# Expert stage in turns of six slots instead of four, with one slot fewer per choice

## The chip, the cores and the metric

The kernel runs on one core of a Trainium2 chip. A core has five engines that run their own instruction streams: TensorE (PE: matmuls and transposes), VectorE (DVE), ScalarE (ACT), GpSimd (POOL) and SyncE (SP), which here issues most transfers. The metric is the device time of one execution in microseconds (us). Three runs of the kernel before took 7048.81, 7054.92 and 7059.2 us; the median is 7054.92.

## The reference

The program is a network of two graph layers and two feed-forward layers over 12500 rows of 256 features. The change touches only the last, a layer of eight experts of which each row uses two:

```python
gate_logits = x_flat @ Wg + bg + bias
topk_vals, topk_idx = jax.lax.top_k(gate_logits, TOP_K)          # TOP_K = 2 of 8 experts
topk_w = jax.nn.softmax(topk_vals, axis=-1)
combine = (jax.nn.one_hot(topk_idx, NUM_EXPERTS) * topk_w[..., None]).sum(axis=1)
h = jax.nn.relu(jnp.einsum('td,edh->teh', x_flat, W1) + b1)       # 256 -> 512
y = jnp.einsum('teh,ehd->ted', h, W2) + b2                        # 512 -> 256
out = jnp.einsum('ted,te->td', y, combine)                        # added to x
```

The kernel does not compute all eight experts for every row; it sorts the rows by their expert, once for the first choice and once for the second, and runs each row through its own two.

## The kernel before

The rows are padded to 98 tiles of 128 (NT = 98). The stages in order are: the schedule and first projection; the first edge stage; slice tokens and attention; the second projection; the second edge stage (a loop whose iteration goes through 64 steps of 128 edges, two groups of 32); `finish_and_route`, which ends the second graph layer, normalizes, chooses two experts a row and scatters each row twice into the DRAM table `routed`, into the region of its expert and choice; `plan_tiles`; and `experts`, the last.

`plan_tiles` makes, with short vector instructions, two lists: for each slot the first row of its tile in `routed` (`slot_row`) and its expert (`slot_expert`). A slot is one tile of 128 rows of one expert. Eight experts with 98 tiles of rows can fill at most 98 + 7 = 105 tiles per choice, since each expert but one can add one partly filled tile; HALF is the number of slots per choice. Slots past the last real one point to rows of padding, and are worked like the others.

`experts` goes through the 2 x HALF slots in turns of R = TURN slots. The slots of a turn are written out in the code and each has its own buffer number q; a loop (`Fori`) runs over the turns. Turns outside the loops are written out a second time: the first, the one in which the first choice ends and the second begins (`change`), and the last. For one tile:

- SP loads 128 rows of `routed` into `xs[q]` (L2117), R tiles ahead of the tile it replaces, as soon as that one's `y` is made.
- TensorE transposes it (L2163, `turn_tile`), does the hidden layer in 8 matmuls (L2174, `hidden`) and the second layer in 4 (L2184, `out_of`). In its program it does `turn_tile(tile + 2)`, `hidden(tile + 1)`, `out_of(tile)`.
- DVE copies the transposed rows out of PSUM (L2213, `xt`), copies the expert's first-layer weights and both biases to `now[q]` (L2217), and, when the second layer is done, adds the bias (L2222), saves the row numbers (L2226) and scales by the row's share (L2228, `y`). In its program it does `prepare(tile + 2)` and then `finish(tile)`, so L2213 and L2217 of one tile stand behind L2228 of the tile three before.
- ACT applies the bias and relu to the hidden layer (L2255).
- POOL adds the 128 result rows into the output in DRAM (L2134), by an indirect transfer.

Before each turn, SP reads the turn's R row numbers (L2107) and TensorE and DVE its R expert numbers (L2111) from SBUF into registers, with one read instruction and checks on each number; DVE's last turn reads R - 2, since it prepares two tiles ahead. The order of the work is the order of the code on each engine; between engines, counting semaphores set it (`now_made`, `xt_made`, `hid_made`, `y_made`, `loaded`, `scattered`). TensorE's `hidden` waits for `now_made` of its tile.

Of the kernel before, what the change touches and what calls it, by code (L numbers as in the profile page):

```python
# [17 lines left out]
NT = -(-N // P)  # L18
# [22 lines left out]
NX, FF = 8, 512  # L41
# [4 lines left out]
REG = (NT + 1) * P  # L46


TURN = 4
HALF = NT + NX  # L50
SLOTS = 2 * HALF
assert SLOTS % TURN == 0
REGIONS = 2 * NX
# [1935 lines left out]
def plan_tiles(nc, c):  # L1989
# [5 lines left out]
    with ExitStack() as ctx:  # L1995
        def sb(name, shape, dt=F32):
            return ctx.enter_context(nc.sbuf_tensor(f"pt_{name}", shape, dt))
# [11 lines left out]
        skip = sb("skip", [P, 2, NX])  # L2009
        ramp_i = sb("ramp_i", [P, HALF], I32)  # L2010
        slot = sb("slot", [P, 2, HALF])
        over = sb("over", [P, 2, HALF])
        past = sb("past", [P, 2, HALF, NX - 1])
        jump = sb("jump", [P, 2, HALF, NX - 1])
        skipped = sb("skipped", [P, 2, HALF])
# [65 lines left out]
def experts(nc, c, weights):  # L2081

    with ExitStack() as ctx:
        def sb(name, shape, dt=F32):
            return ctx.enter_context(nc.sbuf_tensor(f"ex_{name}", shape, dt))
# [3 lines left out]

        R = TURN  # L2090
        now = sb("now", [P, R, UPW])
# [250 lines left out]
```

## Time and profile before

| | |
|---|---|
| median of three runs | 7054.92 us (7048.81 to 7059.2) |
| profiled execution | 7051.65 us |
| its span | 7049.9 us |
| PE busy | 4848.3 us (69%) |
| DVE busy | 4404.0 us (62%) |
| POOL busy | 3889.1 us (55%) |
| ACT busy | 2370.1 us (34%) |
| mean granted TensorE clock | 0.71 |
| `experts`, from the first transpose to the end | 6208.66 to 7049.9 us |

Busy times are of the engine over the whole span, so they average over stages with different limits. The chain that ended last is followed back from the last instruction; it shows which engine's time the end of the program stands on. "issue" is time in which an engine waited for nothing that the profile shows, which includes register and branch instructions. One group of instructions on the page can have twice the count of the code, since one matmul of 32-bit numbers is recorded as two.

### The profile page before, as it was taken

How to read it: one execution, taken by the hardware profiler on the slowest of the kernel's cores; microseconds unless marked ns; L12 is line 12 of the kernel's file. 1: busy time of each engine (PE TensorE's matmuls, PEld its weight loads, DVE VectorE, ACT ScalarE, POOL GpSimd, SP SyncE). 2: the span in 40 equal slices, each digit the busy share in tenths (PEclk: the TensorE clock that was granted, in tenths of full speed). 3: DMA queues.
4: the chain of work that ended last, by engine and by line, in shares of the span. 5: the costliest groups of instructions: out<-in, count | busy, mean ns of one | idle time of the engine just before them, and what ended most of it. 6: DMA issues, size and time to landing. Idle time of an engine off the chain costs nothing. (4 is left out here: it accounts for less than half of the span.)

```text
span 7049.9 us, 103932 instructions
## 1 busy us (share of the span) xinstructions
PE 4848.3 (69%) x22307; PEld 3519.7 (50%) x22308; DVE 4404.0 (62%) x15874; ACT 2370.1 (34%) x5002; POOL 3889.1 (55%) x3787
## 2 busy tenths in 40 slices
PE   5577777777777558877856666666666653379999
PEld 5455555555555335545734334334334333368888
DVE  5567767767767667664556666666666666444444
ACT  4333333333333124432533323323333234322222
POOL 0677777777777210001147777777777745534444
PEclk8555555555555679997977777777777765589999
DMA  3322222222222331214533333333333336444444
GB/s 118 81 58 58 58 58 58 58 58 58 58 58 58 103 118 64 75 62 135 187 104 106 106 106 106 106 106 106 107 106 106 107 101 213 153 87 68 68 68 63
DMA packets 470390, 647.79 MB, mean 92 GB/s; under 512 B 116180, under 2 KB 355477, under 8 KB 470069
## 3 DMA queue, kind: packets, MB, share of 16 engines
q0 software_dynamic: 173680, 387.99, 23.5%
q1 hardware_dynamic: 296493, 257.73, 12.0%
q14 instruction: 181, 1.48, 0.1%
q8 instruction: 36, 0.59, 0.0%
HBM read 497.63 MB, written 147.77 MB: 92 GB/s over the span
## 5 line engine op out<-in xcount | busy, mean ns | idle before, releaser
L696 POOL DMA_INDIRECT ea_rows<-a_table,ea_src_now x1664 | 1607.5, 966 | 651.8 <-issue 468.4
L696 POOL DMA_INDIRECT eb_rows<-b_table,eb_src_now x1664 | 1601.4, 962 | 567.0 <-issue 478.3
L943 PE MATMUL bank<-ea_msg,ea_hot 128*128 128x136 f32 x3328 | 1135.9, 497 | 85.9 <-DVE ea_msg L820 83.8
L943 PE MATMUL bank<-eb_rows,eb_hot 128*128 128x257 f32 x3328 | 1069.2, 457 | 83.0 <-DVE eb_hot L824 82.0
L943 PEld LDWEIGHTS bank<-ea_msg,ea_hot 128*128 128x128 f32 x3328 | 880.8, 329 | 206.6 <-issue 104.1
L842 DVE TENSOR_TENSOR b_sums<-b_sums,bank 128x257 f32 x1664 | 704.4, 423 | 234.6 <-PE bank L943 198.3
L842 DVE TENSOR_TENSOR a_sums<-a_sums,bank 128x136 f32 x1664 | 490.6, 295 | 390.6 <-PE bank L943 345.6
L943 PEld LDWEIGHTS bank<-eb_rows,eb_hot 128*128 128x128 f32 x3328 | 583.4, 213 | 271.1 <-issue 111.5
L2134 POOL DMA_INDIRECT out<-ex_y,ex_token x212 | 350.8, 1655 | 517.8 <-DVE ex_y L2228 501.8
L824 DVE TENSOR_SCALAR eb_hot<-ramp_row,eb_place,eb_weight 128x128 f32<-128x128 f32 x1664 | 570.2, 366 | 22.7 <-ACT eb_weight L866 22.7
L1550 POOL TENSOR_TENSOR hp_x<-hp_x,hp_b_out 128x1792 f32<-128x1792 f32 x14 | 55.8, 3986 | 937.1 <-DMA hp_att_bias<-L_gnn_mag_b 681.1
L853 ACT ACTIVATE eb_away<-bank,minus_ramp 128x512 f32<-128x512 f32 x416 | 286.0, 687 | 706.2 <-PE bank L890 706.2
L820 DVE TENSOR_TENSOR ea_msg<-ea_rows,ea_weight 128x128 f32<-128x128 f32 x1664 | 447.2, 287 | 38.3 <-ACT ea_weight L866 38.3
L729 DVE TENSOR_SCALAR ea_hot<-ramp_row,ea_place 128x128 f32<-128x128 f32 x1664 | 469.6, 298 | 0.0
L2255 ACT ACTIVATE ex_hid<-bank,ex_now 128x128 f32<-128x128 f32 x848 | 242.4, 368 | 654.2 <-PE bank L2174 654.2
L853 ACT ACTIVATE ea_away<-bank,minus_ramp 128x512 f32<-128x512 f32 x416 | 285.8, 687 | 517.7 <-PE bank L890 517.7
L2174 PE MATMUL bank<-ex_xt,ex_now 128*128 128x128 f32 x3392 | 420.7, 277 | 19.0 <-issue 18.1
L2174 PEld LDWEIGHTS bank<-ex_xt,ex_now 128*128 128x128 f32 x3392 | 397.5, 193 | 30.9 <-issue 30.5
L2184 PE MATMUL bank<-b_sums,ex_hid 128*128 x1696 | 401.0, 379 | 0.0
L1798 POOL DMA_INDIRECT routed<-fr_xn,fr_place x196 | 202.8, 1035 | 244.8 <-DVE fr_place L1894 189.1
L2184 PEld LDWEIGHTS bank<-b_sums,ex_hid 128*128 128x128 f32 x1696 | 306.0, 190 | 32.9 <-issue 0.2
L897 PE MATMUL bank<-ea_dst_parts,ea_node_of 128*128 x1664 | 313.2, 207 | 13.0 <-ACT ea_node_of L855 13.0
(498 smaller groups left out, 8100.5 us busy)
## 6 DMA issues: line engine op xcount, KB each, us to landing
ex_xs<-routed SPq DMA_DIRECT2D x212, 129.5 KB, 2.0
ea_rows<-a_table,ea_src_now POOLq DMA_INDIRECT x1664
eb_rows<-b_table,eb_src_now POOLq DMA_INDIRECT x1664
swt<-st_swt SPq DMA_DIRECT2D x14, 1792.0 KB, 6.5
hp_swt<-swt SPq DMA_DIRECT2D x14, 1792.0 KB
b_table<-hp_rows SPq DMA_DIRECT2D x14, 903.0 KB, 6.3
fr_h<-b_table SPq DMA_DIRECT2D x14, 903.0 KB
x_gp<-x SPq DMA_DIRECT2D x14, 896.0 KB, 5.2
```

The lines of the kernel that those rows point to most:

```text
L696: nc.gpsimd.indirect_dma_start(rows[:, p, s, :], None, table, bass.IndirectOffsetOnAxis(ap=src_now[:, p, s:s + 1], axis=0)).then_inc(gathe ...
L729: return v.tensor_scalar(hot[:, q % 2, s, :], c.ramp_row[:, :], place[:, p, q * Q + s:q * Q + s + 1], None, ALU.is_equal)
L820: message = v.tensor_tensor(msg[:, q % 2, s, 0:HEADS * HC].rearrange("p (h c) -> p h c", h=H), rows[:, p, k, 0:HEADS * HC].rearrange("p (h ...
L824: one_hot = v.tensor_scalar(hot[:, q % 2, s, :], c.ramp_row[:, :], place[:, p, k:k + 1], weight[:, 0, k:k + 1], ALU.is_equal, ALU.mult)
L842: v.tensor_tensor(acc[:, bass.ds(n * width, width)], acc[:, bass.ds(n * width, width)], ring[s][:, 0:width], ALU.add).then_inc(added, 1)
L853: nc.scalar.activation(away[:, q % 2, :], spread_bank[q % 2][:, :], ACT.Abs, bias=c.minus_ramp[:, 0:1]).then_inc(away_made, 1)
L897: op = nc.tensor.matmul(s_bank[:, k * 3 * H:(k + 1) * 3 * H], node_of[:, q % 2, s * P:(s + 1) * P], dst_parts[:, bass.ds(n * 3 * H, 3 * H) ...
L943: nc.tensor.matmul(ring[k % Q][:, 0:width], hot[:, k // Q % 2, k % Q, :], rhs, start=True, stop=True).then_inc(summed, 1)
L2134: nc.gpsimd.indirect_dma_start(c.out, bass.IndirectOffsetOnAxis(ap=token[:, q:q + 1], axis=0), y[:, q, :], None, compute_op=ALU.add).then_ ...
L2174: op = t.matmul(c.bank[2 + q % 2][:, k * P:(k + 1) * P], now[:, q, ch * FF + k * P:ch * FF + (k + 1) * P], xt[:, q % 2, ch * P:(ch + 1) * ...
L2184: op = t.matmul(c.bank[4 + q % 2][:, 0:D], hid[:, q % 2, k * P:(k + 1) * P], weights[:, bass.ds(expert, 1), UPW + k * D:UPW + (k + 1) * D] ...
L2255: op = nc.scalar.activation(hid[:, q % 2, k * P:(k + 1) * P], c.bank[2 + q % 2][:, k * P:(k + 1) * P], ACT.Relu, bias=now[:, q, W1 + k:W1 ...
```

## The change

The turn has six slots in place of four, and with it the buffers `now`, `xs`, `token` and `y`, which have one for each slot of a turn. `xt` and `hid` keep two. The slots per choice become 105 in place of 106, 210 in all; so there are 35 turns in place of 53. The choice changes in turn 17 (105 // 6), with 3 slots of the first choice in it, where it was turn 26 with 2.

```diff
-TURN = 4
-HALF = NT + NX
+TURN = 6
+HALF = NT + NX - 1
 SLOTS = 2 * HALF
 assert SLOTS % TURN == 0
```

On DVE, at the head of the loop over turns (L2111 is the read of the expert numbers and its checks, L2213 the first instruction of work in the turn):

```order
 L2241 ISA
 L2111 TENSOR_LOAD slot_expert
-L2111 ISA x8
+L2111 ISA x12
 L2212 REGISTER_ALU
 L2213 COPY ex_xt<-bank 128x256
```

There is still one read instruction, for six numbers in place of four, and behind it stand 12 checking instructions, two for each number, where 8 stood. The body of the loop behind it has six tiles in place of four, and is run 32 times in place of 50 over the two loops.

On TensorE, ahead of the last turn, the same read and checks stand ahead of the first transposes of the turn:

```order
 L2201 COMPARE_AND_BRANCH
 L2111 TENSOR_LOAD slot_expert
-L2111 ISA x8
+L2111 ISA x12
 L2163 MATMUL bank<-ident,ex_xs 128x128 x2
 L2174 MATMUL bank<-ex_xt,ex_now 128x128 x8
```

TensorE reads all six numbers in its last turn too. On SP, where the stage begins (L2107 is the read of the row numbers, L2117 a load of rows):

```order
 L2114 UNCONDITIONAL_BRANCH
 L2107 TENSOR_LOAD slot_row
-L2107 ISA x8
+L2107 ISA x12
+L2117 ISA
+L2117 DMA ex_xs<-routed 128x259
+L2117 ISA
+L2117 DMA ex_xs<-routed 128x259
 L2117 ISA
 L2117 DMA ex_xs<-routed 128x259
```

The four more checks stand ahead of the first load, and the two more loads among the six that now fill the buffers.

## Rows read from the trace of the kernel before

**Rows 1.** The page's slices: granted TensorE clock, in tenths, 40 equal slices

```profile
PEclk8555555555555679997977777777777765589999
```

**Rows 2.** Busy table of 100 us: PE, PEld, DVE, ACT, POOL, PEclk, DMA share, GB/s

```profile
6500.00:6600.00 100.00, 97.71 (x670) 89.81 (x669) 47.89 (x127) 29.72 (x104) 43.20 (x26) 1.00 0.42 67
```

**Rows 3.** Chain of waits, 6494 to 6500: start us, us, what

```profile
6494.78 0.22 PE bank L2163 x2
6494.99 1.79 PE bank L2174 x16
6496.78 1.73 PE bank L2184 x8
6498.51 0.22 PE bank L2163 x2
6498.73 0.40 issue
6499.14 0.91 PE bank L2174 x6
```

**Rows 4.** Chain of waits over the stage: hidden layers behind boundaries

```profile
6249.93 2.02 PE bank L2174 x16
...
6608.15 2.02 PE bank L2174 x16
6623.43 2.02 PE bank L2174 x16
...
7013.04 2.02 PE bank L2174 x16
```

**Rows 5.** Timeline of DVE at that boundary: start, us, operation, [idle before]

```profile
6495.27 0.35 DVE L2228 TENSOR_SCALAR ex_y<-ex_full,ex_xs 128x256 f32<-128x256 f32 x1
6497.87 0.42 DVE L2213 COPY ex_xt<-bank 128x256 f32<-128x256 f32 x1 [2.25 <-issue]
6498.21 0.82 DVE L2217 COPY ex_now<-b_sums 128x1284 f32 x1
```

**Rows 6.** Timeline of DVE ahead of the two written-out turns: four numbers, two numbers

```profile
6619.87 0.35 DVE L2228 TENSOR_SCALAR ex_y<-ex_full,ex_xs 128x256 f32<-128x256 f32 x1
6622.16 0.42 DVE L2213 COPY ex_xt<-bank 128x256 f32<-128x256 f32 x1 [1.94 <-issue]
...
7024.76 0.35 DVE L2228 TENSOR_SCALAR ex_y<-ex_full,ex_xs 128x256 f32<-128x256 f32 x1
7026.07 0.42 DVE L2213 COPY ex_xt<-bank 128x256 f32<-128x256 f32 x1 [0.95 <-issue]
```

**Rows 7.** Chain of waits ahead of the stage's first load: SP's queue

```profile
6205.31 0.16 SPq L2107
...
6205.58 0.16 SPq L2107
```

**Rows 8.** Waits, 6400 to 7050: engine, line, waited for, total, times, longest

```profile
POOL out L2134 <- DMA out<-ex_y,ex_token: 3.0, 1, 3.0
```

**Rows 9.** Timeline of PE on entry into the second loop

```profile
6632.75 1.89 PE L2184 MATMUL bank<-b_sums,ex_hid 128*128 x8
6634.69 0.41 PE L2163 MATMUL bank<-ident,ex_xs 128*128 128x128 f32 x2
```

**Rows 10.** Busy table of the edge stage, columns as in rows 2

```profile
4817.00:4820.00 3.00, 0.41 (x4) 0.27 (x3) 1.01 (x3) 0.00 (x0) 2.39 (x3) 0.97 0.46 121
4820.00:4823.00 3.00, 0.00 (x0) 0.00 (x0) 0.00 (x0) 0.00 (x0) 2.08 (x4) 0.50 0.36 99
```

**Rows 11.** DMA queues (packets, MB, share): 6400 to 7050, then all of 4300 to 5500

```profile
q8 instruction: 1, 0.02, 0.0%
q14 instruction: 2, 0.02, 0.0%
...
q0 software_dynamic: 45444, 125.11, 38.9%
q1 hardware_dynamic: 11640, 2.19, 0.9%
```

## What I predict, and how it follows

> **What bounds the kernel now.** I read the coarse slices first: in the last quarter TensorE's granted clock is at its full level of 2.4 GHz, where most of the program runs below it [rows 1]. That quarter is the expert stage. The busy table of a stretch inside it then shows TensorE busy 97.7 of 100 us, and DVE, ACT and POOL busy less than half as much [rows 2]. So the stage is bound by TensorE, and the path to the end of the program is its tile time plus what it idles.
>
> The chain of waits across one turn boundary gives both [rows 3]. One tile is 0.22 us of transposes (L2163), 1.79 of the hidden layer (L2174) and 1.73 of the second layer (L2184): 3.73 us from 6494.78 to 6498.51, back to back. At the boundary there is one idle piece of 0.40 us ahead of L2174, and the hidden layer behind it takes 2.02 where the others take 1.79 [rows 3, 4]: 0.63 together. Turn starts on the chain confirm it: from 6249.93 to 7013.04 there are 49 turns of 15.574 us [rows 4]; four tiles are 14.92, so a boundary costs 0.65.
>
> Who ends that idle? The row calls it "issue", and the DVE rows name it. DVE finishes the last tile of a turn with L2228 at 6495.27, and its next instruction, the copy L2213, starts only at 6497.87; L2217, the weight copy, runs 6498.21 to 6499.03, and TensorE starts L2174 at 6499.14 [rows 3, 5]. That L2174 needs exactly this `now` buffer (`now_made`). Between L2228 and L2213 DVE branches, reads the turn's expert numbers into registers (L2111) and checks them. So the boundary is DVE's register work, 2.60 us from L2228 to L2213, of which about 2 us hide behind TensorE's tile and the rest is TensorE's idle time.
>
> **What the change removes.** Two tiles: 212 to 210 slots, every slot the same work: 2 x 3.73 = -7.5 us. Boundaries: 53 turns become 35. Before, 51 boundaries delay TensorE (the last, where only two numbers are read, does not). The 49 turns of rows 4 hold 763.11 - 49 x 14.92 = 32.0 us over tile time; the two boundaries ahead of them I take at 1.2 together (idle pieces somewhat shorter at the loop's entry), so 33.2 in all.
>
> **What it adds at each boundary.** The order shows the register read followed by 12 checking instructions where there were 8, on DVE, TensorE and SP alike. The trace has DVE's price at two sizes, in the two turns written out after loops. At the change of choice, with four numbers, L2228 to L2213 is 6619.87 to 6622.16, 2.29 us; in the last turn, with two numbers, 7024.76 to 7026.07, 1.31 us [rows 6]. In both, the transposes that L2213 needs had ended, so this is register work: 0.98 us for two more numbers. (Inside the loop four numbers take 2.60, so the branch is 0.31.) A turn of six reads two more than a turn of four: by these rows 2.60 becomes 3.58 and the `now` buffer comes 0.98 later.
>
> Nothing hides that: TensorE already waits at this point, and it has only the same 3.73 us of other work queued before L2174. So a boundary becomes 0.65 + 0.98 = 1.63, with an idle piece of about 1.4 us where 0.40 stands. Bounds for the added cost: below, SP's own register work on the chain before the stage's first load, where one number's pair of checks recurs every 0.27 us (6205.31 to 6205.58) [rows 7]; if only that grows, and at SP's pace, two numbers cost 0.51 to 0.54. Zero growth, the lower end, would need the read and the checks to overlap, which 1.31 against 2.29 speaks against. Above, if the whole 2.60 grew in proportion, it would be 1.30. I take 0.98, the row nearest to it in engine, instruction and place.
>
> The Trainium skill (Runtime: NRT & Kernel Launch, section "Instruction fetch mechanics") says that a register load costs about 200 ns a register even in bulk. By that figure alone, as an estimate, two registers would add 0.4 us on DVE and the sum would end at about 7050; with the checks at SP's 0.54 beside it, it would be 0.94, which agrees with the 0.98 of rows 6.
>
> After: 35 turns have 34 boundaries. 33 read six numbers: 33 x 1.63 = 53.8. The last, written out, reads R - 2 = 4 numbers: like the one written out before, where the turn took 6608.15 to 6623.43 = 15.28 [rows 4], 0.36. Sum 54.2; against 33.2 that is +21.0.
>
> **The rest.** SP's first register read stands on the path ahead of the stage's first load [rows 7]: two more numbers, +0.5. The two more loads it issues come behind those that TensorE waits for. In the planning stage the vectors shrink from 212 to 210 elements: nothing. The deeper buffers (`xs`, `y`, `token`) buy nothing: in 650 us of the stage the only wait on a transfer is one of POOL, 3.0 us [rows 8], which TensorE's rows do not show. `now` gets six buffers while its wait in L2216 still asks for tile - 4, met long before: no cost either way. POOL and SP take their register work off the path.
>
> **TensorE's own register read** grows too. It is nearly uncovered already: on entry into the second loop the transposes start at 6634.69, where the matmuls ahead of them, started at 6632.75, take 1.73 and so end at 6634.48, 0.21 late [rows 9]. With 0.98 more TensorE would be up to 1.2 late at the transposes. But this comes in the same stretch in which it afterwards waits 1.4 for DVE, so the two overlap and do not add; I put 0 on it.
>
> **Sum.** -7.5 + 21.0 + 0.5 = +14.0 us. Against the profiled execution (7051.65, its span 7049.9 and 1.75 around it) that is 7065.7. The median of the runs shown is 7054.92, 3.3 above it; on that footing 7068.9. I predict 7069.
>
> **Rivals.**
> A. DVE's added register work costs SP's price, 0.5 in place of 0.98: 33 x 0.48 = 15.8 less, net -1.8: 7053. For it: the checks are the same instructions. Against: rows 6.
> B (the other side, faster). The read and its checks take no longer for six numbers than for four, because something else in the 2.60 us is the floor: then a boundary stays at 0.65, the overhead is 33 x 0.65 + 0.4 = 21.9, 11.3 less than before, and with the two tiles -18.8, or -18.3 with SP: 7037. It decides if the growth is below 0.1 us a turn; it is faster by 0.2% below 0.13. Against: the two-number boundary.
> C. TensorE's own register read becomes the bound and adds to DVE's delay. It decides once TensorE is more than 1.4 us late at its transposes. At most another 33 x 0.98 = 32: 7101. For it: the 0.21 [rows 9]; against: a sixth and fifth tile also give its queue longer to run ahead.
> D. The clock falls in the longer idle pieces. In the edge stage, where TensorE goes idle for several us, the granted clock falls from 0.97 to 0.50, the lower level of 1.2 GHz [rows 10]. Here the idle piece is 1.4 us between 22 us of matmuls. If it fell each turn, the first hidden layer would take some 3.6 in place of 1.8: 33 x 1.8 = 60, 7129.
> E. The longer loop body no longer stays in the instruction store. The same section of the Trainium skill says that a taken branch whose target is outside the two resident pages stalls for a fetch. Against it, rows: in 650 us of the stage, some 41 loop turns, the instruction queues moved 3 packets, and in 1200 us of the edge loop, whose body of 64 steps is longer than six tiles on DVE, none [rows 11]. A fetch on each turn, at the 3.0 us for which POOL once waits for a transfer [rows 8], would be 99: 7168.
>
> **How the numbers follow.** The forecast, with its own range 7062 to 7076, 0.60. A 0.15; B 0.08; C 0.10; D and E together 0.05; the rest, 0.02, anywhere. The range 7048 to 7086 takes in the forecast, A and the lower half of C, and leaves out B, D and E and the top of C: about 2 in 10. The 0.2% that a measurement can tell from no change is 14.1 us, so the line to "slower" runs at 7069.0, right through the forecast: a little over half of its 0.60 lies above (0.33), and C, D and E add 0.15: 0.48. Faster 0.09 (B and a trace of A); within 0.2%: 0.43.
>
> **What would show it.** In the profile after: DVE's L2213 idle "issue" in the loop 3.2 us where it was 2.24; the idle piece ahead of L2174 about 1.4; a turn of six tiles 6 x 3.73 + 1.63 = 24.0 us; 210 tiles in the counts; TensorE's share in the stage about 94% in place of 97.7; the waits of the deeper buffers still absent. A turn of 23.0 shows B, 23.5 A, 25 C. A granted clock below 1.00 in the stage shows D, instruction packets by the dozen E. The forecast is wrong if the two sizes of rows 6 are not on one line, since six is beyond both.

## The result, and the profile after

The changed kernel takes 7071.64 us (median of 21 runs, 7057.7 to 7078.89), the kernel before 7057.55 in the same sessions (21 runs). The ratio is 1.0019, 95% interval 1.0012 to 1.0026: 13 us slower by the ratio and 14.1 by the medians, where 14.0 were forecast. Its profiled execution took 7064.44 with a span of 7062.7, 12.8 us above that of before.

The page of the changed kernel shows a clock like that of [rows 1] (the stage is the last five of the 40 slices, an eighth of the span, and not its last quarter, as the prediction has it) and, in the group of the hidden layer, who ends TensorE's idle time ahead of it. The fields are busy us, mean ns, idle before and its releaser; the first line is of the kernel before, the others of the changed one:

```profile
L2174 PE MATMUL bank<-ex_xt,ex_now 128*128 128x128 f32 x3392 | 420.7, 277 | 19.0 <-issue 18.1
...
PEclk8555555555555679988977777777777765599999
L2174 PE MATMUL bank<-ex_xt,ex_now 128*128 128x128 f32 x3360 | 414.9, 277 | 12.0 <-DVE ex_now L2217 11.6
```

3360 records are 16 for each of 210 tiles. TensorE's idle time ahead of the hidden layer has fallen, then, and not risen; the timeline below shows where the rest went. The busy table of the same 100 us as [rows 2] has TensorE at 95.1 where it was 97.7:

```profile
6500.00:6600.00 100.00, 95.10 (x648) 86.21 (x647) 46.17 (x123) 28.48 (x100) 42.03 (x26) 1.00 0.42 66
```

From the first transposes of the stage to the end of the span, it was 7049.9 - 6208.66 = 841.2 us before and is 7062.7 - 6209.39 = 853.3 now: +12.1. Of the two tiles come -7.5, so the boundaries cost 19.6 more, where 21.0 were forecast.

The turns are not alike, though. TensorE's timeline over two turns of the changed kernel (start us, us, operation, idle before):

```profile
6261.81 0.41 PE L2163 MATMUL bank<-ident,ex_xs 128*128 128x128 f32 x2 [0.51 <-issue]
6266.89 2.02 PE L2174 MATMUL bank<-ex_xt,ex_now 128*128 128x128 f32 x16 [0.77 <-DVE ex_now L2217]
6286.69 0.41 PE L2163 MATMUL bank<-ident,ex_xs 128*128 128x128 f32 x2 [1.10 <-issue]
6309.88 0.41 PE L2163 MATMUL bank<-ident,ex_xs 128*128 128x128 f32 x2 [0.42 <-issue]
6314.92 2.02 PE L2174 MATMUL bank<-ex_xt,ex_now 128*128 128x128 f32 x16 [0.72 <-DVE ex_now L2217]
6334.72 0.41 PE L2163 MATMUL bank<-ident,ex_xs 128*128 128x128 f32 x2 [1.11 <-issue]
```

Each L2163 with an idle piece opens a turn. In every second turn TensorE is 1.10 us late at its transposes and never waits for `now` after; in the others it is 0.42 late there (0.51 in the first one shown) and then waits 0.72 for DVE. Two turns last 6314.92 - 6266.89 = 48.03 us, 24.02 each, where 24.0 was forecast. DVE alternates too (its timeline):

```profile
6286.08 0.35 DVE L2228 TENSOR_SCALAR ex_y<-ex_full,ex_xs 128x256 f32<-128x256 f32 x1
6289.20 0.42 DVE L2213 COPY ex_xt<-bank 128x256 f32<-128x256 f32 x1 [2.77 <-issue]
...
6693.92 0.35 DVE L2228 TENSOR_SCALAR ex_y<-ex_full,ex_xs 128x256 f32<-128x256 f32 x1
6697.60 0.42 DVE L2213 COPY ex_xt<-bank 128x256 f32<-128x256 f32 x1 [3.33 <-issue]
```

L2228 to L2213 is 3.1 us in one kind of turn and 3.7 in the other, where [rows 5] has 2.60. DVE's is long where TensorE's delay is short, and the other way round. The chain of waits names the part: in a turn of the long kind it runs through DVE's queue, and the first piece of L2111, the read itself, takes 1.42 us, with six checks of 0.28 behind it (each check is two instructions, 0.19 and 0.02, with gaps).

```profile
6694.39 1.42 DVEq L2111
6695.84 0.19 DVEq L2111
6696.07 0.02 DVEq L2111
6696.12 0.19 DVEq L2111
```

If the rest is the same in the other turns, 0.8 is left for their read. The run without TensorE's checks, below, has both kinds of turn on its chain and shows it (L2115 is its number for the read): 0.81 in place of 1.42.

```profile
6699.64 1.42 DVEq L2115
...
6723.79 0.81 DVEq L2115
```

SP's queue at the start of the stage took 0.30 for four numbers in the kernel before (first line) and takes 0.74 for six, with the pairs of [rows 7] behind it, one every 0.26 us:

```profile
6204.97 0.30 SPq L2107
...
6204.73 0.74 SPq L2107
...
6205.50 0.16 SPq L2107
...
6205.77 0.15 SPq L2107
```

### The profile page after: what moved, and what is told of

It is laid out like the page before. It is cut to its first block and busy times, and to the rows that moved or that the text cites. A ratio compares the mean times of both kernels' runs of the same rounds, so it can differ in the third digit from the quotient of the medians.

```text
span 7062.7 us, 103344 instructions
## 1 busy us (share of the span) xinstructions
PE 4864.2 (69%) x22255; PEld 3519.1 (50%) x22256; DVE 4410.8 (62%) x15864; ACT 2368.7 (34%) x4994; POOL 3887.1 (55%) x3785
## 3 DMA queue, kind: packets, MB, share of 16 engines
q1 hardware_dynamic: 296205, 257.46, 12.1%
## 5 line engine op out<-in xcount | busy, mean ns | idle before, releaser
L943 PE MATMUL bank<-eb_rows,eb_hot 128*128 128x257 f32 x3328 | 1092.2, 465 | 83.0 <-DVE eb_hot L824 82.0
L2174 PE MATMUL bank<-ex_xt,ex_now 128*128 128x128 f32 x3360 | 414.9, 277 | 12.0 <-DVE ex_now L2217 11.6
L2174 PEld LDWEIGHTS bank<-ex_xt,ex_now 128*128 128x128 f32 x3360 | 393.1, 192 | 20.9 <-issue 19.4
```

The lines of the kernel that those rows point to most:

```text
L943: nc.tensor.matmul(ring[k % Q][:, 0:width], hot[:, k // Q % 2, k % Q, :], rhs, start=True, stop=True).then_inc(summed, 1)
L2174: op = t.matmul(c.bank[2 + q % 2][:, k * P:(k + 1) * P], now[:, q, ch * FF + k * P:ch * FF + (k + 1) * P], xt[:, q % 2, ch * P:(ch + 1) * ...
```

## What the experiments had to tell apart

Two things were open. Why do the reads alternate? The list of experts is of 4-byte numbers, and I take its first to stand at a multiple of 16 bytes. TensorE reads six from number 6t, so at 24t bytes, and DVE six from 6t + 2, at 24t + 8: in each turn one of the two starts at a multiple of 16 and the other 8 bytes past one, and they swap with every turn. That is theory 1. It fits the turns shown: the one that starts at 6286.69 is turn 3, in which TensorE reads from byte 72 and is 1.10 late, and DVE from byte 80 and takes 3.1. Theory 2 is that the reads disturb each other, or that the timing of one turn is carried to the next. And what bounds the boundary: DVE alone, as the prediction had it, or TensorE's own read as well?

### Every read from a multiple of 16 bytes

```diff
+c.pe_list, c.dve_list = (sb(name, [1, (SLOTS // TURN + 1) * 8], I32) ...)    # rows of 8, six used
-expert = experts_of(turn * R, R, mybir.EngineType.PE)
+expert = own_list(c.pe_list, turn, R, mybir.EngineType.PE)                     # from turn * 8
-ahead = experts_of(turn * R + 2, R - 2 if final else R, mybir.EngineType.DVE)
+ahead = own_list(c.dve_list, turn, R - 2 if final else R, mybir.EngineType.DVE)
```

(`plan_tiles` fills the two lists with three more copies.)

> The six-slot kernel with the expert numbers of each turn stored once more for TensorE and once for DVE, each turn's six in a row of eight numbers (32 bytes), so that every read starts at a multiple of 16 bytes. Theory 1, the start address sets the time of the register read: six numbers from a multiple of 16 take about 0.7 us on DVE in every turn, the alternation of long and short turns is gone, DVE's L2228 to L2213 is 3.09 us in every turn, a turn is 22.40 + 0.40 + 0.49 + 0.23 = 23.5 us in place of 24.0, and the whole 16 us shorter than the six-slot kernel, about level with the kernel before (ratio 0.9997). Theory 2, the alternation comes from the two engines reading the same partition at about the same time or from the timing of one turn carried into the next: the turns still alternate, 48.0 us for two, ratio 1.002.

Measured: ratio 0.9998 (0.9989 to 1.0008). TensorE's timeline has the same small delay in each turn; the first line to the last is 23.53 us:

```profile
6704.93 0.41 PE L2172 MATMUL bank<-ident,ex_xs 128*128 128x128 f32 x2 [0.42 <-issue]
...
6708.88 0.38 PE L2172 MATMUL bank<-ident,ex_xs 128*128 128x128 f32 x2
6709.35 2.02 PE L2183 MATMUL bank<-ex_xt,ex_now 128*128 128x128 f32 x16
...
6728.46 0.41 PE L2172 MATMUL bank<-ident,ex_xs 128*128 128x128 f32 x2 [0.42 <-issue]
```

(L2172 is this kernel's number for the transposes.) DVE's L2228 to L2213 is 6705.00 to 6708.09, 3.09 us, in each. The timeline marks no wait for `now`, but there is one: this L2183, the hidden layer behind the boundary, starts 0.47 us after the transposes ahead of it, where 0.22 is the rule, and takes 2.02. So the boundary is 23.53 - 22.40 = 1.13 us, just what DVE's short read was expected to cost (0.40 + 0.49 + 0.23), and more than TensorE's own 0.42 + 0.37. The reads come from other lists now, but each engine still reads six numbers at the same place of its program, and the alternation and 0.5 us a turn are gone.

### Every read 8 bytes past it

The same rows, shifted by two numbers, so that this run differs from the last one by the addresses alone.

> The same as the run before it, but each row of eight is shifted by two numbers, so that every read starts 8 bytes past a multiple of 16. Theory 1: the read of six numbers takes about 1.4 us in every turn on DVE and TensorE is 1.1 us late at its transposes in every turn; L2228 to L2213 is 3.70 us; every turn takes 22.40 + 1.50 + 0.23 = 24.1 us with no alternation; whole 4 us above the six-slot kernel, ratio to before 1.0025. Theory 2: alternating turns, two in 48.0 us, ratio 1.002.

Measured: ratio 1.0028 (1.0017 to 1.0040). TensorE's timeline:

```profile
6710.48 0.41 PE L2172 MATMUL bank<-ident,ex_xs 128*128 128x128 f32 x2 [1.09 <-issue]
6734.62 0.41 PE L2172 MATMUL bank<-ident,ex_xs 128*128 128x128 f32 x2 [1.08 <-issue]
```

24.14 us a turn, no alternation, and DVE at 3.71 us. Theory 2 falls: both engines read at the same places of the program in all three kernels, and only the start address decides.

This run also has reads off a multiple of 16 in the turns written out after loops, as the kernel before does in [rows 6]: four numbers in its last turn, 2.31 us from L2228 to L2213 (7048.04 to 7050.35), and six in the turn in which the choice changes, 3.31 us (L2237 and L2222 are its numbers for the two):

```profile
6637.92 0.35 DVE L2237 TENSOR_SCALAR ex_y<-ex_full,ex_xs 128x256 f32<-128x256 f32 x1
6641.23 0.42 DVE L2222 COPY ex_xt<-bank 128x256 f32<-128x256 f32 x1 [2.96 <-issue]
```

With 1.31 for two, that is a straight line of 1.0 us for two numbers, as long as the reads start off a multiple of 16.

### Without the range checks

```diff
-... engines=[engine], min_val=0, max_val=NX - 1)[1]
+... engines=[engine], min_val=0, max_val=NX - 1, skip_runtime_bounds_check_because="...")[1]
```

and the same for SP's rows, with six slots and with four.

> The six-slot kernel without the range checks behind the register reads of TensorE, DVE and SP (two instructions for each number). Theory 1, the register work of DVE and TensorE is the whole boundary: six numbers lose 6 x 0.28 = 1.66 us on DVE, L2228 to L2213 falls to 1.4 and 2.0 us, under what hides behind one tile, so TensorE does not idle at all, a turn is 22.4 us, and the whole is 34 x 1.6 = 54 us plus 1.6 at the start shorter than the six-slot kernel: ratio to before about 0.994. Rival, most of the boundary is the branch or the start of a new turn on TensorE itself: the idle pieces stay above 0.5 us and the ratio above 0.999.

> The four-slot kernel without the range checks. Theory 1: L2228 to L2213 falls from 2.60 to 1.50 us, TensorE's idle piece of 0.40 and its 0.23 behind it go, a turn is 14.93 us in place of 15.57, 33 us plus 1 at the start less: ratio 0.995. So the difference between four and six slots would then be the two tiles alone, 7.5 us. Rival as in the run before: ratio above 0.999.

Measured: 0.9943 (0.9927 to 0.9960) with six slots, 0.9962 (0.9948 to 0.9976) with four. The busy table of the six-slot one shows TensorE without any idle time, and its turns take 22.40 us:

```profile
6500.00:6600.00 100.00, 100.00 (x700) 93.22 (x699) 51.91 (x135) 30.05 (x106) 45.81 (x28) 1.00 0.46 70
```

DVE's L2228 to L2213 is 1.33 and 1.93 us by turns in it, and 1.48 in the first loop and 1.59 in the second of the four-slot one, whose turn is 14.98 us on average, 0.04 above four tiles. Without the checks the rest of the boundary, the reads and the branch, hides; so no idle time is due to the branch or the start of a turn on TensorE itself. The medians, 7017.21 and 7026.19, are 9 us apart in favour of six slots. The intervals of the two overlap, but the turns of the two traces say the same: 35 of 22.40 are 10 us less than 53 of 14.98, of which two tiles make 7.5.

### Checks off on one engine

The six-slot kernel again, with the checks dropped on DVE alone, then on TensorE alone.

> The six-slot kernel without the range checks on DVE alone; TensorE and SP keep theirs. Theory (both engines' register reads bound the boundary, each in its own turns): DVE's L2228 to L2213 falls to 1.3 and 1.9 us and TensorE never waits for now; what is left is TensorE's own read: 1.10 us late at the transposes in every second turn and 0.42 in the others, each with 0.37 of slower start behind it: two turns 44.80 + 1.47 + 0.79 = 47.06 us in place of 48.03, 16 us below the six-slot kernel, ratio to before 0.9997. The prediction's step (DVE's read alone bounds, TensorE's own hides in it and costs 0): once DVE's delay is gone, what TensorE's own costs would show as at most its 0.2 us, and the ratio falls to about 0.995.

> The six-slot kernel without the range checks on TensorE alone; DVE and SP keep theirs. Theory (each bounds its own turns): the transposes are on time, and TensorE idles only for now: in turns with DVE's short read (3.09 us from L2228 to L2213) 0.89, in those with the long one (3.70) 1.50, each with 0.23 behind: two turns 44.80 + 1.12 + 1.73 = 47.65 us in place of 48.03, 6 us below the six-slot kernel, ratio 1.0011. The prediction's step (TensorE's own read costs 0): two turns stay at 48.0 and the ratio at 1.002.

Measured: 1.0003 (0.9994 to 1.0012) without DVE's checks, 1.0012 (1.0003 to 1.0021) without TensorE's. TensorE's timeline of the first:

```profile
6656.89 0.41 PE L2167 MATMUL bank<-ident,ex_xs 128*128 128x128 f32 x2 [1.07 <-issue]
6680.08 0.41 PE L2167 MATMUL bank<-ident,ex_xs 128*128 128x128 f32 x2 [0.41 <-issue]
6703.93 0.41 PE L2167 MATMUL bank<-ident,ex_xs 128*128 128x128 f32 x2 [1.07 <-issue]
```

and of the second:

```profile
6679.98 2.02 PE L2178 MATMUL bank<-ex_xt,ex_now 128*128 128x128 f32 x16 [0.90 <-DVE ex_now L2221]
6704.11 2.02 PE L2178 MATMUL bank<-ex_xt,ex_now 128*128 128x128 f32 x16 [1.49 <-DVE ex_now L2221]
6727.65 2.02 PE L2178 MATMUL bank<-ex_xt,ex_now 128*128 128x128 f32 x16 [0.90 <-DVE ex_now L2221]
```

In the first, TensorE's own delays stay where they were (1.07 and 0.41) and two turns take 47.04 us against 47.06 expected. In the second the transposes are on time and all idle time is for `now`, 0.90 and 1.49: two turns take 6727.65 - 6679.98 = 47.67 against 47.65. By the ratios the second run can't be told from the changed kernel (1.0019, 1.0012 to 1.0026); the turns tell them apart, and so does the stage, 6.1 us shorter (853.3 to 847.2). So each engine's read is enough to hold TensorE by itself; in the changed kernel they overlap, and the later one sets each turn.

### The four-slot kernel, with DVE's read aligned

In the kernel before, DVE reads four numbers from number 4t + 2, always 8 bytes past a multiple of 16. Here it has its own list, from 4t:

```diff
+c.pe_list, c.dve_list = (sb(name, [1, (SLOTS // TURN + 1) * 4], I32) ...)    # dve_list begins with slot 2
```

> The four-slot kernel with DVE's expert numbers stored once more so that its read of four starts at a multiple of 16 bytes; in the kernel before it starts 8 bytes past one in every turn. If the start address sets the time: DVE's read of four, about 0.8 us before, falls to 0.3 to 0.5, L2228 to L2213 from 2.60 to about 2.2, the idle piece of 0.40 ahead of L2174 nearly goes, a turn is 15.1 to 15.2 us in place of 15.57, ratio 0.997. If only reads of more than four numbers feel the address, nothing changes: 15.57, ratio 1.0000.

TensorE gets a list too, but its reads start at multiples of 16 bytes in both kernels.

Measured: 0.9962 (0.9949 to 0.9976), more than expected. The busy table:

```profile
6700.00:6800.00 100.00, 100.00 (x699) 93.07 (x698) 50.32 (x133) 30.02 (x106) 46.94 (x27) 1.00 0.44 70
```

and DVE's timeline:

```profile
6678.33 0.35 DVE L2237 TENSOR_SCALAR ex_y<-ex_full,ex_xs 128x256 f32<-128x256 f32 x1
6680.29 0.42 DVE L2222 COPY ex_xt<-bank 128x256 f32<-128x256 f32 x1 [1.61 <-issue]
```

1.96 us in place of 2.60, which is nearly all hidden: TensorE has no idle time left, with all checks still in, and a turn is 14.99 us on average where it was 15.57. This shows directly that DVE's read set the boundary before. Moving its list by eight bytes gives about as much as dropping every check (14.98).

### Fewer slots alone

> The four-slot kernel with 104 slots per choice in place of 106, so 208 tiles in 52 turns (where all 105 tiles of a choice were filled, its last would be left out). It prices the slots alone: four tiles and one boundary less, 15.57 us by the prediction's terms: ratio 0.9978, and a turn stays at 15.57. Rival: the removed slots are cheaper than others, since they only hold padding: under 10 us, ratio above 0.9986.

(`HALF = NT + NX - 2`.) Measured: 0.9979 (0.9970 to 0.9988), 14.2 us between the medians; from the first transposes to the end the stage takes 7029.5 - 6204.98 = 824.5 us, 16.7 less than before, where the terms give 15.57. The turns themselves stay at 15.57. The term of 3.73 us a slot holds. That padding costs as much as rows do follows from the stage and the turns; the interval of the ratio alone reaches just past the rival's 0.9986.

### How the read takes its numbers

Without checks, rows of eight, and all eight numbers read:

```diff
-... numbers[0:1, bass.ds(turn * 8 + 0, n)], ...
+... numbers[0:1, bass.ds(turn * 8 + 0, 8)], ...
```

> The six-slot kernel without range checks, with each turn's expert numbers in an own row of eight from a multiple of 16 bytes, and all eight numbers read (two of them unused). Theory (a read takes numbers in groups of four where it starts at a multiple of 16, about 0.16 us a group, and one by one at about 0.22 otherwise and for what is left over): eight cost 0.3, less than the 0.7 of six from the same address, so DVE's L2228 to L2213 falls below the 1.33 us of six without checks, to about 1.0. Rival (time goes with the count of numbers, and a bad address only adds a constant): 1.5 to 1.6 us. In either case both are hidden, a turn is 22.4 us and the ratio to before 0.994.

> The same with the rows shifted by 8 bytes. Theory: all eight one by one, 1.8 us for the read, L2228 to L2213 about 2.4 us. Rival (constant for the address): 1.6 + 0.6 = 2.2 us.

Measured: the first has ratio 0.9949 (0.9935 to 0.9962); the second has a single run, 7039.05 us. DVE's timelines, first the one from a multiple of 16, then the one 8 bytes past it:

```profile
6687.51 0.35 DVE L2239 TENSOR_SCALAR ex_y<-ex_full,ex_xs 128x256 f32<-128x256 f32 x1
6688.62 0.42 DVE L2224 COPY ex_xt<-bank 128x256 f32<-128x256 f32 x1 [0.76 <-issue]
```

```profile
6685.18 0.35 DVE L2239 TENSOR_SCALAR ex_y<-ex_full,ex_xs 128x256 f32<-128x256 f32 x1
6687.55 0.43 DVE L2224 COPY ex_xt<-bank 128x256 f32<-128x256 f32 x1 [2.02 <-issue]
```

1.11 us for eight numbers, less than the 1.33 for six from the same kind of address, and 2.37 for eight from the other. The rival, a price by count with a constant for the address, would have eight dearer than six in both. From L2228 to L2213, the address is worth:

| numbers read | from a multiple of 16 | 8 bytes past | difference |
|---|---|---|---|
| 2, with checks, last turn | 1.31 | 1.31 | 0 |
| 4, with checks | 1.96 | 2.60 | 0.64 |
| 6, with checks | 3.09 | 3.70 | 0.61 |
| 6, without | 1.33 | 1.93 | 0.60 |
| 8, without | 1.11 | 2.37 | 1.26 |

(The first row is the last turn of the four-slot kernel: 6992.77 to 6994.08 with the aligned list, and [rows 6] before.) One group of four saves 0.6, two groups twice that; two numbers alone save nothing, nor do the two left over in a read of six. These reads fit "four at a time where it starts at a multiple of 16 bytes, singly otherwise". Other offsets (4 or 12 bytes) were not tried, and what in the engine does this stays open.

The run of eight numbers off a multiple of 16 shows one thing more. The busy table has TensorE at 99.98 of 100 us in it, yet its turn is 22.81 us where 22.40 is the tile time: in its timeline two hidden layers behind each boundary start 0.1 to 0.2 us late and take 2.02 where the others take 1.95. That 0.4 a turn, over 34 turns, is the whole difference between its stage and the aligned one's, 814.5 to 801.2 us. A busy share of 100% does not prove that nothing waits; the length of a turn does.

## Why the prediction came out, and where a step failed

The sum (+14.0) and the turn (24.0 us) were met, but not by the road described. Of the signs named in advance, the idle piece of about 1.4 us ahead of L2174 is in no turn: it is 0.72 in every second turn and absent in the others, and TensorE's share is 95.1% where 94 was said.

- **Tiles, -7.5.** Held: the fewer-slots run gives 14.2 by medians and 16.7 by the stage, where the terms gave 15.57.
- **DVE's register work sets the idle time, and six numbers lengthen it.** Right as a mechanism. The size was 3.58 in each turn by a straight line through two and four numbers; it is 3.70 and 3.09 by turns, 3.40 on average. The straight line was the failed assumption, and the prediction named it as what could fail. Both points of [rows 6] start 8 bytes past a multiple of 16, and there the line is straight (1.31, 2.31 and 3.31 in turns written out); with six numbers every second read starts on a multiple of 16 and leaves the line. The start addresses (4t + 2 against 6t + 2 numbers) were there to be compared. In the other turns 3.70 is 0.12 above 3.58, 0.08 of it because the loop adds 0.39 to a turn of six (3.31 to 3.70) where it added 0.31 to one of four; why is open.
- **"TensorE's own register read ... I put 0 on it."** This step failed: the two reads do overlap, but it is not always DVE's that ends last. In half the turns TensorE's read is the later one: 1.10 us at the transposes and 0.37 of slower start behind them, 1.47 together, where DVE's short read alone would have cost 0.89 + 0.23 = 1.12; the run with every read aligned has 1.13. The run without TensorE's checks gives the price back: 0.36 us over two turns, 6 us in all. What held is that the two overlap and do not add, so rival C, which would have added them, was wrong as well, and so was its condition: TensorE's read took over at 1.10 us late, below the 1.4 that it named. The 0.21 of [rows 9] was the sign that its cover was nearly used up.
- The two errors cancel: DVE's work is 0.18 a turn less on average than I took, TensorE's own 0.18 more (0.35 in every second turn). A boundary costs (48.03 - 44.80) / 2 = 1.61 against 1.63. The agreement of the total is in part luck.
- **SP's read ahead of the first load, +0.5.** Under-sized: 0.74 for the read where SP's took 0.30 for four, and 0.51 for two more checks, 0.95 together. Two numbers beyond a group of four cost 0.44. This is read from SP's own rows: the start of the stage as a whole moves by more than that from one trace to the next.
- **Deeper buffers, nothing.** Held. The same single wait of POOL for a transfer stands in the waits of the changed kernel as in [rows 8], and with the boundaries gone four and six slots are 9 us apart by medians, of which two tiles explain 7.5 and the 0.04 left in each four-slot turn about 2.
- **Rivals.** A (SP's price in every turn) and B (no growth) are out by the rows of DVE: the growth from 2.60 is 0.49 in the aligned turns, close to A's, but 1.10 in the others. D and E too: the granted clock in the 100 us is 1.00 and the instruction queues moved 4 packets from 6400 to 7050.

The Trainium skill (Runtime: NRT & Kernel Launch, "Instruction fetch mechanics") gives about 200 ns a register for TENSOR_LOAD, even in bulk. The rows agree for numbers read singly: DVE's eight take 0.44 us more than its six off a multiple of 16 (2.37 and 1.93, both without checks), and SP's six 0.44 more than its four, 0.22 a number. For an aligned group of four they don't: SP's read of four took 0.30 in all, and DVE's eight are cheaper than its six.

The lowest ratio here is that of the changed kernel without range checks, 7017.21 us and 0.9943. Its interval overlaps those of the eight-number run (0.9949), of the four-slot kernel without checks and of the one with DVE's list aligned (0.9962 each), so their order is not shown by the times; the turns speak for six slots, since nothing remains at their boundary.

## What to carry to other kernels

Before unrolling a loop further to save its turns, find out what a turn costs: if it is work in proportion to what is unrolled (here a register read and its checks for each slot), fewer turns save only the branch and can cost more, since the longer piece sticks out of its cover. List every engine that does the same serial work, not just the one the wait names, for the second may be just beneath it. Where numbers are read into registers in a loop, put each read's start at a multiple of 16 bytes and drop checks on numbers that are in range by construction; either alone removed all of the idle time that the profile shows for TensorE from the four-slot kernel. Then measure the turn, not the busy share.

## What the hardware showed that I had not expected

- A register read on DVE costs 0.6 us less for each full group of four numbers when it starts at a multiple of 16 bytes; eight aligned numbers (1.11 us from L2228 to L2213) are cheaper than six aligned (1.33) and less than half of eight off it (2.37).
- Each checked number costs 0.28 us on DVE and 0.26 on SP, most of it in the first of its two instructions (0.19 and 0.16 us).
- TensorE's queue of matmuls covers its own read of four numbers (from a multiple of 16) with nothing to see in most turns, but leaves 0.42 us of an aligned read of six and 1.10 of an unaligned one, checks included; with the checks gone it covers both.
